# Softmax maxima carried in an extra row of a product, and four heads' maxima taken later, in a two-layer gated attention and expert kernel

**Trace summary.** One profiled execution on the slowest core, in us unless ns is written; L12 is line 12 of the kernel. 1 busy time (PEld: TensorE's weight loads), 2 busy tenths in 40 slices (PEclk: granted clock), 3 DMA queues, 4 the chain that ended last, 5 costly groups with the idle time before them and its releaser, 6 DMA issues. The chain is left out here.

```text
span 518.6 us, 8174 instructions
## 1 busy us (share of the span) xinstructions
PE 431.5 (83%) x2827; PEld 350.0 (67%) x2827; DVE 329.5 (64%) x778; ACT 246.1 (47%) x542; POOL 135.1 (26%) x138
## 2 busy tenths in 40 slices
PE   3675997958799988999988997978892879999796
PEld 1342453536599777897777976977882768778675
DVE  2887466556987459994599956595321247455595
ACT  1123685616288464685555965333350155444232
POOL 6533000005101045000360002350268060001440
PEclk9997998888799999999999999689796789999999
DMA  7996100053000000000000000240223332211230
GB/s 203 299 357 85 24 0 1 1 188 99 1 2 2 0 2 0 1 2 1 2 0 1 2 1 1 62 121 2 62 83 112 111 102 82 82 63 46 76 104 20
DMA packets 27768, 31.19 MB, mean 60 GB/s; under 512 B 5104, under 2 KB 25120, under 8 KB 27472
## 3 DMA queue, kind: packets, MB, share of 16 engines
q1 hardware_dynamic: 23328, 23.92, 14.6%
q0 software_dynamic: 4400, 6.75, 5.7%
HBM read 25.68 MB, written 7.60 MB: 64 GB/s over the span
## 5 line engine op out<-in xcount | busy, mean ns | idle before, releaser
L1650 DVE RECIPROCAL egh<-egh 128x256 bf16<-128x256 bf16 x44 | 76.7, 1742 | 7.4 <-ACT egh L845 7.4
L1288 PE MATMUL bank<-kv,probs 128*128 128x65 f32 x512 | 65.7, 273 | 3.2 <-DVE ctxn L1758 3.0
L1288 PEld LDWEIGHTS bank<-kv,probs 128*128 128x128 f32 x512 | 63.9, 196 | 3.9 <-issue 2.2
L925 ACT ACTIVATE probs<-bank 128x512 f32<-128x512 f32 x64 | 37.4, 589 | 28.0 <-PE bank L1271 27.3
L1731 DVE TENSOR_REDUCE negm<-bank 128x2 f32<-128x512 f32 x64 | 41.3, 686 | 3.0 <-PE bank L1245 2.8
L680 POOL TENSOR_TENSOR W<-w_in,W 128x512 fp32r<-128x512 f32 x24 | 30.0, 1279 | 48.2 <-issue 31.4
L1245 PE MATMUL bank<-Kh,Qs 128*128 128x256 f32 x128 | 31.5, 335 | 12.9 <-DVE negm L1731 6.1
L1267 PE MATMUL bank<-Qs,Kh 128*128 128x256 f32 x128 | 42.1, 329 | 0.0
L841 ACT ACTIVATE gu_all<-bank 128x512 bf16<-128x512 f32 x44 | 26.1, 593 | 32.8 <-PE bank L1083 32.7
L1448 PEld LDWEIGHTS bank<-W,hTs 128*128 128x128 f32 x210 | 28.8, 192 | 19.1 <-DVE hTs L1885 9.9
L1448 PE MATMUL bank<-W,hTs 128*128 128x256 f32 (+1 forms) x210 | 33.7, 297 | 9.4 <-DVE hTs L1885 5.3
(11 more groups left out here) (212 smaller groups left out, 967.4 us busy)
## 6 DMA issues: line engine op xcount, KB each, us to landing
xs<-f3A SPq DMA_DIRECT2D x1, 2432.0 KB, 9.7
xin<-xs SPq DMA_DIRECT2D x19, 128.0 KB, 2.1
ys<-y SPq DMA_DIRECT2D x19, 128.0 KB, 2.0
w_q<-in_wq SPq DMA_DIRECT2D x2, 1024.0 KB, 14.3
w_o<-in_woT SPq DMA_DIRECT2D x1, 2048.0 KB, 11.6
w_in<-in_L_ffn_Wg SPq DMA_DIRECT2D x8, 256.0 KB, 3.4
w_in<-in_L_ffn_Wu SPq DMA_DIRECT2D x8, 256.0 KB, 2.7
w_in<-in_L_ffn_Wd SPq DMA_DIRECT2D x8, 256.0 KB, 3.1
```

The lines of the kernel that those rows point to most:

```text
L925: done(act.activation(flat(pT[:, n % 3]), bank1(b, FILL_ST + h)[:], ACT.Exp), "p_ready")
L1288: ins = pe.matmul(bank_v(b, h // 2)[:, at:at + DC + 1], pT[:, n % 3, lt, t * P:(t + 1) * P], kv[:, b * T + lt], start=(lt == 0), stop=(lt ...
L1650: done(dve.reciprocal(eg[:, j], eg[:, j]), "e1")
```

**Timings so far.**

| what | before |
|---|---|
| time, median of 3 runs | 520.66 us (520.35 to 520.68) |
| profiled execution, its own time | 520.47 us |
| profiled execution, span | 518.6 us |
| TensorE matmuls busy | 431.5 us (83%), 2827 instructions |
| VectorE busy | 329.5 us (64%) |
| ScalarE busy | 246.1 us (47%) |
| GpSimd busy | 135.1 us (26%) |
| mean granted TensorE clock | 0.934 |

**Reference program.**

```python
def _L1_xattn_ref(hidden_q, kv_c, Wq, w_kc_q, w_kc_kv, W_qr, W_kr, Wo):
    q_hk = (hidden_q @ Wq.T).reshape(b, s, H, K)
    q_big = jnp.einsum('bshk,hkq->bshq', q_hk, w_kc_q)
    kv_rope = kv_c * cos[None] + _rotate_half(kv_c) * sin[None]
    q_r = jnp.einsum('bshq,hqr->bhsr', q_big, W_qr)
    k_r = jnp.einsum('bld,hdr->bhlr', kv_rope, W_kr)
    scores = jnp.einsum('bhsr,bhlr->bhsl', q_r, k_r)
    attn = jax.nn.softmax(scores, axis=-1)
    ctx_c = jnp.einsum('bhsl,bld->bhsd', attn, kv_rope)
    ctx_lat = jnp.einsum('bhsd,hkd->bshk', ctx_c, w_kc_kv)
    return ctx_lat.reshape(b, s, H * K) @ Wo.T

x = x + tanh(g_xattn[0]) * layer0_attention(...)
x = x + tanh(g_ffn[0]) * layer0_experts(layernorm(x))
x = x + tanh(g_xattn[1]) * _L1_xattn_ref(layernorm(x), ctx_512, ...)
x = x + tanh(g_ffn[1]) * layer1_experts(layernorm(x))
```

**Modification.** The third product is gone. The trailing keys `Kl` get a row of ones as row 64, and their product takes 65 rows of a new tile `Qm` in place of the 128 rows of `Qs`: rows 0 to 63 are a copy of the leading queries, row 64 is a head's negated maxima. DMAs that ScalarE issues fill `Qm`: 4 heads in a group, two copies of queries and four of a row of maxima each, so 24 DMAs in a batch; two groups fit in the tile at once. The maxima are turned in two lots of 8 heads. The row maxima of heads 12 to 15 move: their scores are made, and VectorE reduces them, between the turned scores of heads 0 to 3. `Qm` takes the space of `xin` and `xT`, so the first loads into `xin` now also wait for the last turned scores.

```diff
...
-        negmT = sb("negmT", [P, S], F32R)
+        negmT = sb("negmT", [NH // 2, S], F32R)
...
-        xin = sb("xin", [P, NXIN, H])
-        xT = sb("xT", [P, 2, 2, HC * P], F32R)
+        Qm = sb("Qm", [P, 8, S], F32R)
+        xin = Qm[:, 0:NXIN].bitcast(F32)
+        xT = Qm[:, NXIN:8].rearrange("p (n a) s -> p n a s", n=2)
...
-        FILL_Q, FILL_S, FILL_ST, FILLS1 = 1, 5, 5 + NH, 5 + 2 * NH
-        def bank1(b, i):
-            return bank[5 + (b * FILLS1 + i) % 2]
-        def wait_fill1(pe, b, i):
-            n = b * FILLS1 + i - 2
+        EARLY = 12
+        TURNS = [("f", 0)] + [("q", n) for n in range(4)] + [("s", h) for h in range(EARLY)]
+        for h in range(NH):
+            TURNS.append(("p", h))
+            if h + EARLY < NH:
+                TURNS.append(("s", h + EARLY))
+            if h == 5:
+                TURNS.append(("m", 0))
+        def bank1(b, kind, i):
+            return bank[5 + (b * len(TURNS) + TURNS.index((kind, i))) % 2]
+        def wait_fill1(pe, b, kind, i):
+            n = b * len(TURNS) + TURNS.index((kind, i)) - 2
             if n >= 0:
-                pb, k = divmod(n, FILLS1)
-                last = pb == B - 1
-                if k < FILL_Q:
+                pb, k = divmod(n, len(TURNS))
+                before, j = TURNS[k]
+                if before == "f":
                     pe.wait_ge(S_["f2_lo"], pb + 1)
-                elif k < FILL_S:
-                    n = 4 * pb + k - FILL_Q + 1
-                    pe.wait_ge(S_["q_split" if last else "q_full"], 2 * n if last else n)
-                elif k < FILL_ST:
-                    pe.wait_ge(S_["m_ready"], NH * pb + k - FILL_S + 1)
+                elif before == "q":
+                    if pb == B - 1:
+                        pe.wait_ge(S_["q_split"], 8 * pb + 2 * (j + 1))
+                    else:
+                        pe.wait_ge(S_["q_full"], 4 * pb + j + 1)
+                elif before == "s":
+                    pe.wait_ge(S_["m_ready"], NH * pb + j + 1)
+                elif before == "p":
+                    pe.wait_ge(S_["p_ready"], NH * pb + j + 1)
                 else:
-                    pe.wait_ge(S_["p_ready"], NH * pb + k - FILL_ST + 1)
-            return bank1(b, i)
+                    pe.wait_ge(S_["mT_sb"], 2 * (pb + 1))
+            return bank1(b, kind, i)
...
+        def qm_at(h):
+            return 4 * (h // 4 % 2) + 2 * (h % 2) + h // 2 % 2
+        def max_at(h):
+            return 8 * (h // 8) + qm_at(h)
+        QM_LOADS = 6
+        def qm_loaded(eng, g):
+            eng.wait_ge(ld_qm[g % 2], 16 * QM_LOADS * (g // 2 + 1))
...
-                    sp.wait_ge(S_["perm_set"], 1)
+                    sp.wait_ge(S_["perm_set"], 2)
                     sp.wait_ge(scattered, 16 * 2 * T * NS)
+                    sp.wait_ge(S_["sT_ready"], NH * B)
...
+                done(act.activation(Kl[DC:DC + 1, :], ident[DC:DC + 1, DC:DC + 1].to_broadcast([1, B * S]), ACT.Copy), "act_const")
...
+                def queries_in(n):
+                    if n < 2:
+                        own(act, "q_hi")
+                    for par in range(2):
+                        at = 4 * (n % 2) + 2 * par
+                        act.dma_start(Qm[0:DC, at:at + 2].bitcast(F32), Qs[DC * par:DC * par + DC, par, 2 * n:2 * n + 2].bitcast(F32)).then_inc(ld_qm[n % 2], 16)
+                def copy_max(g):
+                    act.wait_ge(S_["mT_ready"], 2 * b + g + 1)
+                    for n in range(2):
+                        if b or g:
+                            qm_loaded(act, 4 * b + 2 * (g - 1) + n)
+                    done(act.activation(negmT[:], (bank1(b, "m", 0) if g else bank[7])[0:NP, 0:S], ACT.Copy), "mT_sb")
+                def maxima_in(n):
+                    act.wait_ge(S_["mT_sb"], 2 * b + n // 2 + 1)
+                    for k in range(4):
+                        row = 4 * (n % 2) + k
+                        act.dma_start(Qm[DC:DC + 1, row].bitcast(F32), negmT[row:row + 1, :].bitcast(F32)).then_inc(ld_qm[n % 2], 16)
...
+                    if n < 2:
+                        queries_in(n)
+                    yield
+                for k in range(NP):
+                    if k == 5:
+                        copy_max(0)
+                        maxima_in(0)
+                        maxima_in(1)
...
-                        done(act.activation(flat(pT[:, n % 3]), bank1(b, FILL_ST + h)[:], ACT.Exp), "p_ready")
+                        done(act.activation(flat(pT[:, n % 3]), bank1(b, "p", h)[:], ACT.Exp), "p_ready")
+                        if h == 5:
+                            copy_max(1)
+                        if h in (3, 7):
+                            queries_in(2 + h // 4)
+                        if h in (6, 7):
+                            maxima_in(h - 4)
...
+                def turn_max(g):
+                    if g == 0:
+                        if b:
+                            pe.wait_ge(S_["ctx_ready"], NP * b)
+                        bk = bank[7]
+                    else:
+                        bk = wait_fill1(pe, b, "m", 0)
+                    pe.wait_ge(S_["m_ready"], NH * b + NP * (g + 1))
+                    for t in range(T):
+                        ins = pe.transpose(bk[0:NP, t * P:(t + 1) * P], negm[:, t, g * NP:(g + 1) * NP], ident[:])
+                    done(ins, "mT_ready")
+                def scores(h):
                     par, pr = h % 2, h // 2
-                    bk = wait_fill1(pe, b, FILL_S + h)
+                    bk = wait_fill1(pe, b, "s", h)
                     pe.wait_ge(S_["q_split"], 8 * b + 2 * (pr // 2 + 1))
                     for t in range(T):
                         ins = pe.matmul(bk[:, t * S:(t + 1) * S], Qs[:, par, pr, t * P:(t + 1) * P], Kh[:, kb],
                                         start=True, stop=True)
                     done(ins, "s_ready")
-                    if b:
-                        output(b - 1, h // NP, h % NP)
+                def output_before(lo, hi):
+                    for k in range(lo, hi):
+                        if b:
+                            output(b - 1, k // NP, k % NP)
+                for h in range(NP):
+                    scores(h)
+                    output_before(h, h + 1)
                     if h % 2:
                         yield
-                pe.wait_ge(S_["m_ready"], NH * (b + 1))
-                if b:
-                    pe.wait_ge(S_["ctx_ready"], NP * b)
-                for t in range(T):
-                    ins = pe.transpose(bank[7][0:NH, t * P:(t + 1) * P], negm[:, t], ident[:])
-                done(ins, "mT_ready")
+                for h in range(NP, EARLY):
+                    scores(h)
+                    if h == NP + 1:
+                        turn_max(0)
+                    output_before(2 * h - NP, 2 * h - NP + 2)
+                    yield
                 yield
                 def scores_T(h):
                     par, pr = h % 2, h // 2
-                    bk = wait_fill1(pe, b, FILL_ST + h)
+                    bk = wait_fill1(pe, b, "p", h)
+                    if h % 4 == 0:
+                        qm_loaded(pe, 4 * b + h // 4)
                     for t in range(T):
                         o = bk[:, t * S:(t + 1) * S]
                         kt = slice(b * S + t * P, b * S + (t + 1) * P)
                         pe.matmul(o, Kh[:, kt], Qs[:, par, pr], start=True, stop=False)
-                        pe.matmul(o, Kl[:, kt], Qs[:, par, pr], start=False, stop=False)
-                        if h == 0 and t == 0:
-                            pe.wait_ge(S_["mT_sb"], b + 1)
-                        ins = pe.matmul(o, ident_r[:, h:h + 1].to_broadcast([P, P]), negmT[:], start=False, stop=True)
+                        ins = pe.matmul(o, Kl[0:DC + 1, kt], Qm[0:DC + 1, qm_at(h)], start=False, stop=True)
                     done(ins, "sT_ready")
                 def values(h):
                     m = NP * b + h // 2
                     if h % 2 == 0 and h >= 4:
                         pe.wait_ge(S_["ctx_ready"], m - 1 if b < B - 1 else m)
+                    if h == 0:
+                        pe.wait_ge(S_["mT_sb"], 2 * b + 1)
                     if h == 2:
                         if b == B - 1:
                             pe.wait_ge(S_["ctx_ready"], m)
                 for h in range(NH + 4):
                     if h < NH:
                         scores_T(h)
+                    if h + EARLY < NH:
+                        scores(h + EARLY)
                     if 2 <= h <= NH + 1:
                         values(h - 2)
+                    if h == 5:
+                        turn_max(1)
...
+                def maxima(h):
                     dve.wait_ge(S_["s_ready"], NH * b + h + 1)
-                    done(dve.tensor_reduce(negm[:, :, h], rows(bank1(b, FILL_S + h)), AX.X, ALU.max, negate=True), "m_ready")
-                    if h % 2:
```

(71 more changed lines are left out.)

**Outcome.** Run time went up by 9.1%.

The changed kernel takes 568.66 us (median of 10 runs, 563.20 to 578.45) where the kernel before took 520.67 us (median of 10 runs beside it): the ratio is 1.091, 95% interval 1.088 to 1.095. That is 48 us more, where 510 us was forecast. The profiled execution took 572.71 us, 0.7% above that median.

The account below looks back on a forecast made before the run. In layer 1's attention VectorE was taken to bound the maxima stage and TensorE the turned scores. The terms -15 - 8 + 12 = -11 gave 510 us, 502 to 519 in 8 of 10 cases.

Parts of the forecast that it names:

- 128 matmuls at 0.12 us: Layer 1's turned scores, bounded by TensorE: removing 128 matmuls, neighbours starting 0.12 us apart, takes about 15 us off its path.
- Moving four reductions in a batch: Layer 1's attention: four 0.686 us reductions per batch leave the VectorE-bound maxima stage; about 11 us, of which 8 counted.
- The copies: Layer 1's attention: ScalarE's 24 DMA issues per batch, landing waits and shared banks cost 3 us a batch, 12 in all.
- strongest rival: Turned stage: in-order issues block ScalarE, delaying exponentials and experts' copies, 7 us a batch; about 525 us; slower given 0.12.
- Faster: Whole kernel: the change makes it faster, chance 0.83, against 0.05 for within 0.2% and 0.12 for slower.

**Why the prediction was wrong.**

**The main cause.** The 48 us come from two costs, and neither is the work that was moved or removed. First, with a product that contracts 65 rows instead of 128, TensorE stayed at half clock for 41 us in the first batch and 65 us in the last: with its operands padded by zeros to 128 rows, and nothing else changed, the changed kernel took 548.13 us instead of 568.66, and in the kernel before without its third product the cut from 128 to 65 rows alone cost 21.6 us (515.10 to 536.75). Second, ScalarE spends 0.61 us on each of 64 issues of single-row DMAs, eight of them in a row, and exponentials and copies behind them come late: with the padding in place, bringing four rows in one DMA, which cuts these issues to 16, took the kernel from 548.13 to 520.52 us. There it is within 1% of the kernel before (518.13 us beside it), with everything else in the change still in place. The split of 20.5 and 27.6 us goes by the order of the steps: leaving out the DMAs of maxima first gave 35 us (568.66 to 533.73), and the padding after that 15 us (to 518.77), so the two costs overlap: with fewer issues the clock is also down for less time, about 75 us instead of 113. Why fewer rows keep the clock down, and why it rose again within 10.2 us in the second and third batches with the same product, no run shows.

**128 matmuls at 0.12 us were to leave TensorE's path, 15 us.** The mechanism was right, the size wrong. Leaving the third product out of the kernel before, with nothing added, gave 515.10 us against 519.04, about 4 us, with an interval of the ratio that reaches 1.0005. By the starts of the query products, the second and third batch took 65.6 and 67.3 us instead of 68.3 and 70.0, 2.6 us less in each where 32 x 0.12 = 3.8 were forecast. The first batch gained 0.1 us: the clock fell just ahead of its turned scores and stayed low for 10.2 us, where before it was back after 3.4 us. The last batch gained 4.3 us, but the stretches ahead of the first query products and after the attention, which the edit doesn't touch, were 2.7 and 1.4 us longer in that execution.

**Moving four reductions in a batch out of the stage that VectorE bounds to one where it has room was to give 8 us.** This step failed, and what it had wrong is the room. Both costs above taken out, with heads moved and queries copied, the kernel took 518.77 us, 3.7 us more than the plain removal (515.10). In the second batch of that run the maxima's stage, from its first score product to the first turned score, did shrink from 14.7 to 11.5 us; but the turned stage and what follows, up to the next queries, took 45.9 us where the plain removal took 41.7. Of these 4.2 us, 3.5 lie between the starts of the first and the fifth turned head (10.2 us instead of 6.8 us), where the moved scores and reductions stand. The forecast read VectorE's room from a mean, 35.02 busy of 52.00 us. Windows of the first four turned heads of the second batch, in the kernel before, in the plain removal and in the changed kernel with both costs out (stretch, length, busy us and instructions of TensorE, its weight loads, VectorE, ScalarE and GpSimd, then the granted clock):

```profile
210.00:217.40 7.40, 6.16 (x55) 5.76 (x53) 7.33 (x12) 6.36 (x15) 0.93 (x2) 1.00 0.00 0
```

```profile
212.50:219.30 6.80, 5.45 (x47) 4.96 (x45) 6.73 (x11) 5.90 (x14) 0.93 (x2) 1.00 0.01 2
```

```profile
211.90:222.10 10.20, 7.19 (x55) 5.97 (x52) 10.13 (x15) 7.55 (x16) 0.93 (x2) 1.00 0.01 2
```

VectorE was busy 7.33 of 7.40 us there before the change (in the first batch 6.16 of 7.40), and 10.13 of 10.20 us with four reductions of 0.69 us more, while TensorE waited 1.8 us for reductions. The late scores also share the two banks with the turned ones there; how much of the 3.5 us is theirs, the runs don't part.

**The copies were to cost 3 us a batch, 12 us in all.** The term was mis-sized. The sum put the issues at about 10 us of ScalarE's time in a batch (0.43 us each by the sync engine's load) and took 3 us for them and all waits, with no row for how much would be hidden. An issue took 0.61 us on ScalarE, and in the first batch 5.06 us of issues in a row stood between the copy of the maxima and ScalarE's next work; with the product padded, TensorE waited 26.2 us for exponentials and landings. The forecast's strongest rival had this mechanism, late exponentials and copies, at 7 us a batch or 28 us, beside 27.6 us measured for the 48 issues that were cut. That the sizes agree is luck in part: no row stood behind the 7, and the 27.6 hold some clock. With the clock left out, its 525 us is still 44 us short.

**Not in the sum at all: the clock.** The forecast took TensorE's pitch of 0.12 us for granted because the granted clock was 1.00 in that stage before. With the 65-row product it was 0.50 for 41 us in the first batch, with TensorE busy 10.00 of 10.00 us in three windows in a row, and for 65 us from the last batch's turned scores on; padded to 128 rows the kernel took 20.5 us less. The Trainium skill ("TensorE: Matmul & The Clock Gate", section "Part 1: The HAM clock gate") says that activity releases the throttle. In the first batch the trace doesn't agree: being busy for 30 us in a row didn't bring the clock back, and the measurement decides.

**The direction.** Faster was given a chance of 0.83 on a sum of three terms; the first kept a quarter of its size, the second came to nothing, the third was too small by more than half, and the clock wasn't a term.

**What to carry to other kernels.**

Before cutting rows out of a matmul to make room for something, look at what its clock does: 65 rows cost the same time as 128 (0.12 us between starts) and lost 15 to 22 us through the clock, while zeros in the unused rows cost nothing visible. Read an engine's room in the stretch where the work will stand and not from a mean: VectorE, busy 35.02 of 52.00 us in one batch's stage, was busy 7.33 of 7.40 us where the reductions of the next batch went. Count DMA issues by the engine that makes them and by what stands behind them in its order, at the measured time of one; gather rows into one DMA, since four rows took 0.65 us to issue and one 0.61. A removed instruction need not be worth its pitch: 15 us of matmuls were worth about 4, in a kernel whose mean clock fell from 0.93 or more to 0.92 or less.

**What the runs showed of the hardware.**

- The contraction's rows bear on the granted clock, not on a matmul's time at a given clock. With 65 rows the kernel without its third product took 536.75 us at a mean clock of 0.865 to 0.871, with 128 rows 515.10 us at 0.904 to 0.920, all else equal. Zeros in the added rows do it too: padded with them, the changed kernel's mean clock was 0.897 to 0.900 where it had been 0.831 to 0.841 in most executions.
- The effect shows only where the clock had fallen, and not each time. In the second batch of the 65-row run TensorE ran 99 matmuls in 11.00 us at 1.00; in the changed kernel's second batch the clock fell twice and was back after 6.8 and 10.2 us; in the first batch it stayed down for 41 us in both. What makes the difference is open.
- The shortened product's weight loads took 189 ns at least, and those of the full product before 187 ns. The Trainium skill ("TensorE: Matmul & The Clock Gate", section "Step-by-step: what each phase is for") says that a weight load's time goes by columns and not by rows; the trace agrees.
- A DMA issue on ScalarE's queue took 0.61 us for 1 KB, 0.65 us for 4 KB in four rows and 0.59 us for 128 KB, so here its cost went by the issue and not by the bytes.
- Whether row counts between 65 and 128 behave like either, and whether issues from the idle sync engine would cost nothing, wasn't tried.
